# Two transformer blocks on one core: last MLP products in later steps, two transposed maxima in another PSUM bank, first modulation weights issued by ScalarE

## The diff under test

The last three "down" products of a group, which all stood in step 43 (step 17 of the next group), and the one before them in layer order, are spread: step 42 ends one product earlier, step 43 has two, steps 44 and 45 one each. So they reach into steps 18 and 19 of the next group, whose cross attention starts there. The transposed maxima of that group's first two cross batches (j of 4 and 5, at steps 18 and 20) go to `p_turn` instead of `p_out`, and the wait for the MLP's sums to have left `p_out` moves from j of 4 to j of 6. The step of the store of x becomes 47 instead of 45. ScalarE, instead of SyncE, issues the loads of the weights of the first modulation, as its first work.

```diff
-MLP_COUNTS = ((2, 0, 3, 8, 2, 6, 8, 3), (2, 1, 2, 7, 6, 5, 6, 3))
+MLP_COUNTS = ((2, 0, 3, 8, 2, 6, 7, 2, 1, 1), (2, 1, 2, 7, 6, 5, 5, 2, 1, 1))
...
+        def max_bank(j):
+            return p_turn if j in (GB, GB + 1) else p_out
...
         @block.sync
...
-            for c in range(CT):
-                sp.dma_start(ada[c][:, 0:2 * D], ada_w[c, :, 0:2 * D]).then_inc(ada_loaded, 16)
...
         def turn_max(group, j):
                 pe.wait_ge(max_made, group * 16 + 2 * j + 2)
                 if group or j:
                     pe.wait_ge(queries_less[1], group * 8 + j)
-                if j == 4:
+                if j == GB:
+                    pe.wait_ge(heads_moved, group * 8 + GB)
+                elif j == GB + 2:
                     if group:
                         pe.wait_ge(out_moved, group * 4)
                     else:
                         pe.wait_ge(mod_step, 10)
-                pe.transpose(p_out[:, 0:P], neg_max[:, j % 2, :], ident[:]).then_inc(max_turned, 1)
+                pe.transpose(max_bank(j)[:, 0:P], neg_max[:, j % 2, :], ident[:]).then_inc(max_turned, 1)
...
         @block.scalar
...
+            ada_w = a["L0_xcond_ada_w"].rearrange("(t p) n -> t p n", p=P)
+            for c in range(CT):
+                act.dma_start(ada[c][:, 0:2 * D], ada_w[c, :, 0:2 * D]).then_inc(ada_loaded, 16)
             act.wait_ge(cond_loaded, 16)
...
         def less_max(group, s, b):
                 for e in range(2):
                     dve.scalar_tensor_tensor(q_less[:, j % 2, :, e, :],
-                                             p_out[:, 0:N].unsqueeze(1).broadcast_to([P, CT, N]),
+                                             max_bank(j)[:, 0:N].unsqueeze(1).broadcast_to([P, CT, N]),
```

## The program it belongs to

```python
def block0(x):                       # layer 0, weights [in, out], with biases
    shift_sa, scale_sa, gate_sa, shift_ff, scale_ff, gate_ff = split(silu(cond) @ ada_w + ada_b, 6)
    x = x + gate_sa * (attn16(qkv of ln(x) * (1 + scale_sa) + shift_sa) @ sa_proj_w + sa_proj_b)
    x = x + attn16(q of ln(x), k and v of ctx, masked) @ ca_proj_w + ca_proj_b
    return x + gate_ff * (gelu((ln(x) * (1 + scale_ff) + shift_ff) @ fc1_w + fc1_b) @ fc2_w + fc2_b)

def block1(x):                       # layer 1: rope on q and k, gamma and beta of cond for each norm
    x = x + attn16(rope(q), rope(k), v of adaln1(x)) @ sa_out_w.T
    x = x + attn16(rope(q of adaln2(x)), rope(k of ctx), v of ctx) @ ca_out_w.T
    return x + gelu(adaln3(x) @ ffn_w1.T + ffn_b1) @ ffn_w2.T + ffn_b2

def attn16(q, k, v):                 # 16 heads of 16 channels
    return softmax(q @ k.T / 4) @ v
```

## Where the time went without the edit

| | |
|---|---|
| time, median of 3 | 1657.6 us (1656.59 to 1658.2) |
| the profiled execution: time, span | 1654.51 us, 1652.7 us |
| mean granted TensorE clock | 0.974 |
| busy: PE, DVE, ACT, POOL | 1484.1, 1115.5, 951.8, 718.8 us |
| chain that ended last, by engine | PE 65%, DVE 15%, ACT 8%, issue 8%, POOL 2% |
| 250 to 350 us (layer 0): PE busy, granted clock | 94.23 us, 1.00 |
| 1350 to 1450 us (layer 1): PE busy, granted clock | 91.01 us, 0.97 |
| 1380 to 1385 us: PE busy, granted clock | 3.36 us, 0.97 |
| 1385 to 1390 us: PE busy, granted clock | 4.03 us, 0.50 |

### Its profile

The page is one execution under the profiler, slowest core; times in us unless marked ns, Lnnn a source line. Parts: engine busy times, 40 slices in busy tenths (PEclk is TensorE's granted clock), DMA queues, the critical chain, the costliest instruction groups (busy, mean ns, idle before and its releaser), DMA issues.

```text
span 1652.7 us, 44574 instructions
## 1 busy us (share of the span) xinstructions
PE 1484.1 (90%) x17632; PEld 1292.7 (78%) x17632; DVE 1115.5 (67%) x2407; ACT 951.8 (58%) x1754; POOL 718.8 (43%) x982
## 2 busy tenths in 40 slices
PE   4989999999999999999987889889898898989977
PEld 3868878787888878788786787878788787877866
DVE  4557666666666766667676677766777667676654
ACT  3456565656656566666655656556565565645543
POOL 2133424334342523436546456464654646455421
PEclk9999999999999999999999999999999899999988
DMA  6110100101010010110112000000000000000000
GB/s 202 60 46 10 46 15 15 53 14 55 10 46 15 16 53 16 53 31 24 34 46 65 12 17 15 14 28 11 18 18 11 27 12 17 21 20 2 2 14 14
DMA packets 34251, 49.38 MB, mean 30 GB/s; under 512 B 3488, under 2 KB 24928, under 8 KB 34048
## 3 DMA queue, kind: packets, MB, share of 16 engines
q1 hardware_dynamic: 34048, 46.54, 9.1%
HBM read 38.08 MB, written 8.45 MB: 28 GB/s over the span
## 4 chain that ended last, share of the span: by engine, by line
PE 65%; DVE 15%; ACT 8%; issue 8%; POOL 2%; DMA 0%; SPq 0%; DVEq 0%; ACTq 0%; POOLq 0%
PE score_t L673 8%; PE score L652 7%; PE p_unit L546 6%; PE p_unit L740 5%; PE p_mix L713 5%; PE p_unit L548 5%; PE p_unit L547 5%; DVE neg_max L1111 4%; PE p_out L548 3%; PE p_out L546 3%; PE p_out L547 3%; PE p_mix L577 2%; PE score_t L546 2%; PE score_t L548 2%; PE score_t L547 2%
## 5 line engine op out<-in xcount | busy, mean ns | idle before, releaser
L1111 DVE TENSOR_REDUCE neg_max<-score 128x8 f32<-128x1024 f32 x224 | 273.7, 1222 | 130.8 <-PE score L652 122.1
L652 PE MATMUL score<-k_t,q_t 32*128 32x256 f32 x1792 | 263.7, 413 | 47.5 <-DVE q_less L1121 19.8
L673 PE MATMUL score_t<-q_less,k_t 32*128 32x128 f32 x3584 | 273.8, 293 | 11.5 <-ACT probs_t L972 6.1
L673 PEld LDWEIGHTS score_t<-q_less,k_t 32*128 32x128 f32 x3584 | 230.3, 195 | 23.3 <-issue 21.2
L652 PEld LDWEIGHTS score<-k_t,q_t 32*128 32x128 f32 x1792 | 168.4, 194 | 84.7 <-issue 38.2
L974 ACT ACTIVATE probs_t<-score_t 128x1024 f32<-128x1024 f32 x168 | 172.0, 1024 | 103.4 <-PE score_t L673 90.6
L893 ACT ACTIVATE xt<-p_mix,mod_now 128x128 f32<-128x128 f32 x384 | 154.3, 454 | 94.2 <-PE p_mix L577 64.8
L1315 POOL TENSOR_TENSOR xt_lo<-xt,xt_hi 128x256 fp32r<-128x256 f32 x128 | 94.6, 739 | 243.3 <-ACT xt_hi L898 242.3
L740 PE MATMUL p_unit<-w_out,heads_t 128*128 128x256 f32 x512 | 145.0, 406 | 21.0 <-ACT q_t L937 8.2
L1158 DVE TENSOR_TENSOR hid_lo<-hid,hid_hi 128x256 fp32r<-128x256 f32 x256 | 145.2, 567 | 8.8
L546 PE MATMUL p_out<-w_hi,hid_lo 128*128 128x256 f32 x512 | 147.1, 287 | 0.8 <-issue 0.8
(11 more groups left out here) (158 smaller groups left out, 4270.5 us busy)
## 6 DMA issues: line engine op xcount, KB each, us to landing
ctxt<-in_ctxT SPq DMA_DIRECT2D x16, 512.0 KB, 3.8
side<-gates SPq DMA_DIRECT2D x15, 512.0 KB, 6.3
x_new<-in_x SPq DMA_DIRECT2D x32, 128.0 KB, 2.1
x_mid<-xs SPq DMA_DIRECT2D x8, 512.0 KB, 3.4
x_new<-x_mid SPq DMA_DIRECT2D x32, 128.0 KB, 2.0
out<-xs SPq DMA_DIRECT2D x8, 512.0 KB, 2.9
k_t<-in_L_f_wT SPq DMA_DIRECT2D x2, 1024.0 KB, 5.7
probs_t<-in_L_xcond_fc_w SPq DMA_DIRECT2D x1, 1024.0 KB, 11.4
```

The source lines that it names most:

```text
L652: mm = pe.matmul(score_banks(b, h)[:, r % 2, t * 2 * N:(t + 1) * 2 * N].rearrange("p (e n) -> p e n", e=2), q_t[s][rows(r), t, tokens], k_ ...
L673: mm = pe.matmul(turned_banks(b, h)[:, r % 2, x * N:(x + 1) * N], k_t[s][rows(r), t, e, tokens], q_less[rows(r), j % 2, t, e, :], start=Tr ...
L1111: dve.tensor_reduce(by_half[:, 2 * h:2 * h + 2, 0:CT, :], score_banks(b, h)[:].rearrange("p r (t e n) -> p r t e n", t=CT, e=2), AX.X, ALU ...
```

## Expected

The prediction took TensorE as nearly full in layer 0, but standing at the first cross steps while maxima, ScalarE and short score rounds follow each other. 1657.6 - 0.95 - 5 - about 0.7 us gave 1651 us, range 1642 to 1658 us.

## Timing with the edit

The edit saved 1.1% of the run time.

The changed kernel takes 1638.5 us (median of 4, 1635.45 to 1643.68) against 1657.9 us before: a ratio of 0.9885, 95% interval 0.9866 to 0.9904. The profiled execution took 1635.45 us with a span of 1633.6 us.

A forecast was written before the change was run, and what follows sets the result against it.

The forecast's parts named there:

- layer 1 priced at 0.7 us: Layer 1's cross attention starts: almost nothing expected, since the product in step 18 only fills idle time; about 0.7 us gained.
- the clock staying up: Layer 1, ahead of step 19's scores: with the 1.64 us gap filled the clock may stay up; no size given.
- falling sooner: Layer 1: emptied step 17 brings the clock's fall some 5 us earlier, 20 us lost, 1672 us; slower overall got 0.07.
- Layer 0: First cross steps of layer 0: the chain from step 18's queries starts 0.7 us earlier; seven boundaries give 5 us.
- The start: Kernel start: SyncE's two issues of the modulation weights, 6.47 to 7.42 us, leave its queue and give back 0.95 us.

## Looking back

### Why the prediction was wrong

The prediction was 1651 us, in a range of 1642 to 1658 us; 1638.5 us was measured. The direction was right and the main term was not in the sum.

**The main cause is TensorE's clock in layer 1.** Before, TensorE stood idle for 1.64 us ahead of the scores of step 19, at each of the seven cross attention starts looked at in layer 1, and had 3.36 us of work in the 5 us that end with the first of them; then the granted clock fell to 0.50, the 1.2 GHz level, for mostly 6.8 us, while TensorE had work. A product of 0.7 us in that gap, and one in the next step, stopped most of this. Between the first maxima of groups 8 and 15, time at the lower clock fell from 54.6 to 13.7 us, TensorE's busy time from 642.48 to 628.42 us, and the stretch from 717.41 to 700.74 us: 16.7 of the 19.1 us won. With the products moved and the start left as it was, the kernel took 1640.5 us. Six filler matmuls put into the same gap, with no product moved, took the kernel from 1657.6 to 1646.1 us; at full clock a layer 1 group lasted 98.68 us with the filler and 98.35 us with the change. So filling the gap pays by itself, with work that nobody reads too: that stretch lasted 8.8 us less, of the 16.7 us won by the change. For the rest the product in the next step counts too. With the filler, and no product in the next step, the clock still fell within 6 us of those scores at four of seven starts, with both products at one; with the next step's product kept and the gap left empty it fell at all six starts, but for 3.4 us each.

By the Trainium skill (TensorE: Matmul & The Clock Gate, "Terms") time at a throttled clock costs that time by the share of pulses held back, here half. For the 40.9 us that went, that makes an estimate of 20.5 us; the trace shows 16.7 us of length, which is less. TensorE also waits during a fall (busy 4.03 of 5 us in one of them), which may be why; that was not measured by itself.

**The step that failed: layer 1 priced at 0.7 us.** Half of it was right: the unit of queries of step 17 waits for POOL's low halves, and from it to step 19's scores it took 4.83 us before and 4.84 us after, so the chain gave nothing. The fall of the clock had been read as well, 0.50 for some 5 us. But two opposite outcomes, the clock staying up and falling sooner, were set against each other as if they cancelled. Only the adverse one got a price, 2.5 us at each of eight starts, 20 us and 1672 us in all; the gain of the other was left out of the sum, and the range, which ended 9 us below it, held about half of it. The same 2.5 us on the side of the gain would have made about 1631 us, an estimate; 16.7 us over seven starts, 2.4 us each, were measured. Both outcomes came, but not equally. The clock stayed up past step 19's scores at six of seven starts, with 4.06 us of work in 5 us there instead of 3.36. At two of the seven it fell some 8 us ahead of them, where step 16 had lost a product and the wait behind it had grown from 0.63 to 1.35 us, for 3.4 us each. Two such falls are half of the 13.7 us that were left; the rest is one after a start and one ahead of the first, where the kernel before has one too.

**Layer 0 was put too high.** Five us were expected from seven boundaries at 0.7 us each; six groups gave 1.5 us, and the last group of the layer gave 1.1 us back. The prediction took two products out of step 17; by the table of counts steps 16 and 17 lose one each, 1.42 us together. 0.71 us returned in step 18, and 0.38 us became a new wait of the transposes for ScalarE's modulated rows. The prediction subtracted the product put back, but not the wait that the emptier step uncovers. At that last group the new wait is 0.72 us instead of 0.38 us, and a further one of 0.81 us for ScalarE stands ahead of a unit that did not wait before; the balance of the loss was not followed.

**The start was put too low, by how much stays open.** 0.95 us was expected, the two issues of SyncE. With this part of the change alone the kernel took 1652.0 us, a ratio of 0.9965 (0.9942 to 0.9988), some 5.6 us; on top of the moved products it can't be told from nothing (1638.5 us with it, 1640.5 us without). What varied is the transfer of the first weights. With the modulation's weights issued by ScalarE it took 4.38, 4.28 and 4.33 us in three traces; with them issued just ahead of it by SyncE it took 7.44, 7.56 and 4.83 us, in the same order of issue each time. So those weights ahead of it do not by themselves explain the 7.44 us, and what made the transfer slow in two executions was not found. The first split of weights began 3.95 us sooner after the change than before, but only 1.31 us sooner than in the trace with the products moved and SyncE's issue (11.00 and 12.31 us). In the profiled execution of the whole change group 0 lost most of the lead, with 17.1 us at the lower clock against 10.2 us; with layer 1's step 18 left without a product, which leaves group 0 as it is, the trace still led by 3.0 us behind group 0. So by these two traces that loss belongs to the execution rather than to the code. The Trainium skill (DMA: Bandwidth & Descriptors, "Issuing engines are not separate DMA queues") says that transfers of all issuers interleave on the same 16 engines and that issuing on several engines at once saves only time of issue. The last pair of traces comes near to that, with 0.85 us of the 1.31 us in the issue (7.39 and 6.54 us); whether transfers of two issuers interleave was not read from these traces.

### What to carry to other kernels

Look at the granted clock at every place where TensorE, when it bounds the kernel, has a short gap, not only at how long the gap is: work moved into a gap that shortens no chain can still pay, by keeping the clock up for the work behind it. When a step is emptied, look for the wait that stands right behind it; only what exceeds that wait is won. Two possible outcomes for the clock belong into the sum and the range with a price and a chance each, not into the sum as zero. A transfer time read from one execution is one sample: look at it in another trace before a step is built on it.

### What the runs showed of the hardware

- Adding matmuls made the kernel faster: six more in each layer 1 group, 1657.6 to 1646.1 us.
- At 20 cross attention starts with an idle gap of 1.64 to 1.66 us (three traces) the clock fell to half at every one, from 0.2 us before to 2.6 us after the scores that end the gap; at 22 starts with a gap of 0.92 to 0.95 us (four traces) it fell within 6 us at six.
- Little work in 5 us was not always followed by a fall. Around the gap of 1.64 us it was 3.36 us and the clock fell each time; in the changed kernel the 5 us that end 4.5 us before those scores held 3.37 to 3.53 us at five starts, with the clock at 1.00 all through.
- The same kernel does not have the same clock in each execution: the kernel before took from 1648.81 us at a mean clock of 0.976 to 1662.62 us at 0.967, and the changed one from 1635.45 us at 0.985 to 1643.68 us at 0.979.
- One transfer of 768 KB, issued behind the same two others each time, took 7.44, 7.56 and 4.83 us in three executions.
